# Rounding to fp4 in eight steps instead of four, and a changed order of the stage around it, in an eight-stage transformer kernel on one core

## The chip, the cores and the metric

The kernel runs on one core of one Trainium2 chip. The metric is the device time of one execution in microseconds. PE is TensorE, DVE is VectorE, ACT is ScalarE, POOL is GpSimd, SP is SyncE, which here issues DMAs.

## The reference, cut to what matters

Four layers, each an attention and a feed-forward part, each behind a layer norm, with the result added to x (8 sequences of 512 tokens, width 128). The change is in the feed-forward part of the first layer, in which inputs and weights are rounded to fp4 values, in blocks of 16 with a scale of their own:

```python
_GRID = jnp.array([0.0, 0.5, 1.0, 1.5, 2.0, 3.0, 4.0, 6.0])
_MID = jnp.array([0.25, 0.75, 1.25, 1.75, 2.5, 3.5, 5.0])
def fp4_quant_dequant(x):                      # BLOCK = 16
    xb = x.reshape(shape[:-1] + (shape[-1] // BLOCK, BLOCK))
    scale = jnp.max(jnp.abs(xb), axis=-1, keepdims=True) / 6.0
    scale = jnp.maximum(scale, jnp.float32(1e-12))
    xn = xb / scale
    idx = jnp.searchsorted(_MID, jnp.abs(xn))
    return (_GRID[idx] * jnp.sign(xn) * scale).reshape(shape)
def fp4_linear(x, w):
    return jnp.einsum('bsk,nk->bsn', fp4_quant_dequant(x), fp4_quant_dequant(w))
# inside the stage: x is 128 wide, h is 352 wide
h = silu(fp4_linear(x, w_gate)) * fp4_linear(x, w_up)
return fp4_linear(h, w_down)
```

## The kernel before, in words

X stays in SBUF for the whole kernel, as 8 blocks of 512 tokens (128 partitions, four tiles of 128 x 128). Eight stages follow one another (attention and feed-forward of four layers). Each engine runs its own instruction list, written out by hand, and engines wait for one another by semaphores. A stage begins on every engine when the last block of the stage before is added to X (`stage_starts`). The list of an engine is the order of its work: a wait in it holds back all that is behind it.

The stage of the change is `Fp4Ffn` (lines 798 to 1009). Its rounding is done by `Quantizer` (lines 722 to 795), of which there are three: `q_w` for the weights, once, 1152 elements a partition; `q_x` for the normalised x, 512 elements; `q_h` for the hidden values, 1408 elements (4 tiles of 352). A quantizer works in steps. DVE step 0: maxima of the blocks of 16 (L766), scale (L769), scale made a hair larger (L772), inverse (L775). POOL step 0: v = source times inverse (L789). DVE step 1: the rounding, four instructions (L778 masks out the exponent bits of v, L780 turns them into a constant per element, L782 adds it, L784 subtracts it again and writes bf16). POOL step 1: the rounded values times the scale (L794), into `hq`, `xq` or `wq`.

The stage loops over frames f = -1 to 7, with `nxt` = f + 1 and `later` = f + 2. In a frame PE computes gate and up of block nxt, tile by tile into two banks each (`up`, L864), then transposes hq of block f (L873) and multiplies it with the down weights (`down`, L880), then transposes xq of block later (`turn`, L2296). ACT takes silu of the gate tiles (L913, one buffer) and copies transposed tiles out of PSUM (L907, L926). DVE multiplies up by the gate, tile by tile (`gated`, L949), adds the result of `down` to X (`add`, L955), takes the statistics for the layer norm (L2308, L2313) and does its part of the quantizers. POOL normalises (L2324 epsilon, L2328 centring, L2332 power, L2336 scaling) and does its part of the quantizers. The order on DVE in a full frame is: q_h step 0, statistics of later, add of f - 1, q_h step 1, q_x step 0, gated, q_x step 1. On POOL: q_h step 0, normalising of later, q_h step 1, q_x steps 0 and 1. In the last two frames there is no block later, so no q_x. In frame -1 the first two blocks of x are rounded.

## Time and profile before

| | |
|---|---|
| time, median of 3 runs | 2500.15 us (2499.38 to 2505.76) |
| profiled execution | 2499.38 us, its span 2497.6 us |
| PE busy | 1969.7 us, 79% |
| DVE busy | 1315.3 us, 53% |
| ACT busy | 1009.0 us, 40% |
| POOL busy | 775.0 us, 31% |
| mean granted TensorE clock | 0.885 of full |

Busy times are sums over the whole span, with eight stages of different limits in it. The stage of the change takes about one twelfth of the span, so its limits are to be read in its own stretch. In the rows, L and a number is a line of the kernel; "out<-in" gives the program's names; `f_shared` and `f_own` hold v and the intermediate values of the quantizers, `Pr` holds h and hq, `ctxU` the gate.

### The profile page before, as it was taken

What the parts mean: (1) busy time and instruction counts of PE and PEld (TensorE: products, weight loads), DVE (VectorE), ACT (ScalarE), POOL (GpSimd) and SP (SyncE); (2) the same over time, 40 slices, a digit from 0 to 9 for tenths busy, and PEclk for the clock granted to TensorE, in tenths of its full rate; (3) what the DMA queues carried; (4) which work ended last, traced back from release to release, by engine and by line L of the source; (5) the groups of instructions that cost most, each with busy time, mean ns of one, the idle gap of its engine ahead of it and who ended that gap; (6) DMA issues with size and microseconds to landing.
All of it is one profiled execution on the core that took longest, in us unless ns stands there. A gap on an engine that the chain in (4) does not pass through costs nothing. (4 is left out here: it accounts for less than half of the span.)

```text
span 2497.6 us, 32140 instructions
## 1 busy us (share of the span) xinstructions
PE 1969.7 (79%) x11881; PEld 866.5 (35%) x11881; DVE 1315.3 (53%) x2906; ACT 1009.0 (40%) x1490; POOL 775.0 (31%) x836
## 2 busy tenths in 40 slices
PE   1788888455559989979999967999998457769998
PEld 0233333233325545544444431222222233333343
DVE  0666666277636666731010106888885348934444
ACT  0365665311115555552232212777777222223332
POOL 2376575454431231201010011222220435621110
PEclk9798998677859999989999986999999766779999
DMA  7234222000034234200000013223320100000000
GB/s 180 51 65 84 57 54 50 1 1 0 1 83 81 53 78 77 53 1 0 1 0 0 1 36 68 52 52 81 72 52 1 42 1 0 1 0 9 8 6 13
DMA packets 70371, 91.43 MB, mean 37 GB/s; under 512 B 13356, under 2 KB 63884, under 8 KB 65340
## 3 DMA queue, kind: packets, MB, share of 16 engines
q1 hardware_dynamic: 64648, 84.42, 16.4%
q10 hardware_dynamic: 5568, 4.96, 0.6%
q8 instruction: 95, 1.56, 0.3%
q14 instruction: 60, 0.49, 0.1%
HBM read 49.10 MB, written 39.85 MB: 36 GB/s over the span
## 5 line engine op out<-in xcount | busy, mean ns | idle before, releaser
L508 DVE TENSOR_REDUCE mx<-ps 128x1 f32<-128x512 f32 (+3 forms) x1536 | 765.9, 550 | 369.7 <-PE ps L272 218.6
L418 ACT ACTIVATE Pr<-ps 128x1024 f32<-128x1024 f32 (+3 forms) x768 | 616.2, 811 | 375.2 <-PE ps L249 228.8
L272 PE MATMUL ps<-Kst,Qst 63*128 63x512 bf16 (+3 forms) x1536 | 451.4, 353 | 105.5 <-DMA Kst<-parts_scratch 60.8
L249 PE MATMUL ps<-Qst,Kst 64*128 64x512 bf16 (+3 forms) x1536 | 412.0, 343 | 62.3 <-issue 39.1
L292 PE MATMUL ps<-Pr,V 128*32 128x512 f32 (+3 forms) x3072 | 344.2, 521 | 39.5 <-ACT ctxU L424 28.6
L249 PEld LDWEIGHTS ps<-Qst,Kst 64*128 64x128 bf16 x1536 | 110.5, 95 | 405.8 <-ACT Pr L418 222.7
L2324 POOL TENSOR_TENSOR ve<-mv,eps 128x4 f32<-128x4 f32 x64 | 14.1, 220 | 678.0 <-DVE mv L2313 677.9
L272 PEld LDWEIGHTS ps<-Kst,Qst 63*128 63x128 bf16 x1536 | 123.5, 95 | 247.5 <-DVE mx L508 169.4
L1163 DVE SCALAR_TENSOR_TENSOR f_shared<-ps,w_L_s_w,f_own 128x512 f32<-128x512 f32 x32 | 23.4, 749 | 262.5 <-ACT f_own L1125 227.2
L2296 PE MATMUL ps<-ident,xn 128*128 128x128 f32 x224 | 46.1, 341 | 99.2 <-POOL xn L2336 89.8
L1075 PE MATMUL ps<-f_shared,w_L_h2T 128*128 128x512 f32 x256 | 112.0, 596 | 6.2 <-ACT f_shared L1118 6.2
L1075 PE MATMUL ps<-f_shared,w_L_h1T 128*128 128x512 f32 x256 | 112.0, 595 | 5.6 <-ACT xT L1130 4.8
L864 PE MATMUL ps<-fp_wT,xT 128*128 128x352 f32 x128 | 62.1, 649 | 66.3 <-DVE Pr L949 60.8
L276 PE MATMUL ps<-tri_qk,ident_h 64*128 64x128 bf16 x512 | 109.3, 227 | 0.0
L1644 DVE TENSOR_TENSOR f_shared<-ps,f_shared 128x512 f32<-128x512 f32 x64 | 44.0, 688 | 123.6 <-PE ps L1471 93.6
L292 PEld LDWEIGHTS ps<-Pr,V 128*32 128x32 f32 x3072 | 62.4, 110 | 132.0 <-issue 58.2
L278 PE MATMUL ps<-tri_qk,ident_h 64*128 64x128 bf16 x512 | 107.7, 223 | 0.0
L1190 POOL TENSOR_TENSOR X<-X,ctxU 128x512 f32<-128x512 f32 x8 | 10.1, 1265 | 312.4 <-DVE ctxU L1171 312.4
L254 PE MATMUL ps<-tri_kq,ident_h 64*128 64x128 bf16 x512 | 96.0, 221 | 0.0
L252 PE MATMUL ps<-tri_kq,ident_h 64*128 64x128 bf16 x512 | 95.8, 221 | 0.0
L626 POOL TENSOR_TENSOR rec<-dn,mone 128x16 f32<-128x16 f32 x32 | 92.9, 2904 | 0.0
L1560 ACT ACTIVATE f_shared<-ps 128x512 f32<-128x512 f32 x64 | 38.2, 597 | 133.2 <-PE ps L1468 133.2
(258 smaller groups left out, 3172.4 us busy)
## 6 DMA issues: line engine op xcount, KB each, us to landing
Qst<-parts_scratch SPq DMA_DIRECT2D x48, 384.0 KB, 5.5
Kst<-parts_scratch SPq DMA_DIRECT2D x48, 384.0 KB, 8.5
parts_scratch<-qpart SPq DMA_DIRECT2D x48, 192.0 KB, 2.7
parts_scratch<-kpart SPq DMA_DIRECT2D x48, 192.0 KB, 2.7
parts_scratch<-qpart SPq DMA_DIRECT2D x48, 128.0 KB, 2.6
parts_scratch<-kpart SPq DMA_DIRECT2D x48, 128.0 KB, 2.6
parts_scratch<-qpart SPq DMA_DIRECT2D x48, 64.0 KB, 2.3
parts_scratch<-kpart SPq DMA_DIRECT2D x48, 64.0 KB, 2.3
```

The costliest lines, as they stand in the source:

```text
L249: mm = pe.matmul(out, k.Kst[rows, b.par, 2 * q + tile, P * jt:P * jt + P], k.Qst[rows, b.par, 2 * q + tile, T - W:T], start=True, stop=not ...
L252: pe.matmul(ps[:, 2 * tile + a, 0:P], k.ident_h[rows, 0, :], k.tri_kq[rows, 0, :], start=False, stop=False)
L254: mm = pe.matmul(ps[:, 2 * tile + a, 0:P], k.ident_h[rows, 1, :], k.tri_kq[rows, 1, :], start=False, stop=True)
L272: mm = pe.matmul(ps[:, 4 + a, lo:lo + W], k.Qst[rows, n.par, pair, P * it:P * it + P], k.Kst[rows, n.par, pair, 0:W], start=True, stop=not ...
L276: pe.matmul(ps[:, 4 + a, lo + W - P:lo + W], k.ident_h[end, 0, :], k.tri_qk[end, 0, :], start=False, stop=False)
L278: mm = pe.matmul(ps[:, 4 + a, lo + W - P:lo + W], k.ident_h[end, 1, :], k.tri_qk[end, 1, :], start=False, stop=True)
L292: mm = pe.matmul(ps[32 * a:32 * a + 32, 6, T - W:T], k.V[:, b.par, jt, 4 * q + a, :], k.Pr[:, g % 2, a, 0:W], start=jt == 0, stop=jt == NT ...
L418: act.activation(k.Pr[:, g % 2, 2 * tile:2 * tile + 2, 0:W], ps[:, 2 * tile:2 * tile + 2, 0:W], ACT.Exp).then_inc(self.s_exp.sem, 1)
L508: dve.tensor_reduce(k.mx[:, half, at:at + 1], ps[:, 4 + a, lo:lo + W], AX_X, ALU.max, negate=True).then_inc(self.s_max.sem, 1)
L626: pool.tensor_tensor(k.rec[:, :, :], k.dn2[:, :, :], k.mone[:, 0:1].unsqueeze(2).broadcast_to([P, NT, 4]), ALU.pow) .then_inc(self.s_part. ...
L864: pe.matmul(ps[:, at + t % 2, 0:self.HID], k.xT[:, n.par, P * t:P * t + P], self.wT[:, j, 0:self.HID], start=True, stop=True).then_inc(s.s ...
L1075: mm = pe.matmul(ps[:, at + m, :], w[:, kt, P * m:P * m + P], src[:, kt, :], start=kt == 0, stop=kt == self.KT - 1)
```

## The change

The rounding is done otherwise. Instead of a constant per element made from the exponent bits, v (at most 6 in magnitude) is cut into three parts: c2 is v clamped to -2..2, c4 - c2 with c4 clamped to -4..4, and v - c4. Each part is rounded with a constant of its own, to steps of 0.5, 1 and 2, into bf16, and the three are added in bf16. That makes eight DVE instructions in place of four, one more on POOL (c4 - c2), and a third step of each quantizer. Two more bf16 buffers of the same size are allocated. In `Fp4Ffn` the order on DVE becomes: q_h step 0, statistics, add, q_h step 1, gated, q_h step 2, q_x steps 0, 1, 2. In frame -1 `gated` comes after all steps of q_x for both blocks. On POOL the new q_h step 1 stands ahead of the normalising and step 2 behind it.

```diff
@@ -729,8 +729,7 @@
 
 
     BLOCK = 16
-    EXPONENT = 0x7F800000
-    HALF = 1.5 * 2.0 ** 22
+    HALF, ONE, TWO = (1.5 * 2.0 ** e for e in (22, 23, 24))
 
     def __init__(self, k, name, shape, src, out, at):
 
@@ -738,15 +737,16 @@
         self.s_amax = k.started(f"{name}_amax", 1)
         self.s_scale = k.started(f"{name}_scale", 3)
         self.s_v = k.started(f"{name}_v", 1)
-        self.s_magic = k.started(f"{name}_magic", 2)
-        self.s_raised = k.started(f"{name}_raised", 1)
-        self.s_rounded = k.started(f"{name}_rounded", 1)
+        self.s_cut = k.started(f"{name}_cut", 2)
+        self.s_high = k.started(f"{name}_high", 1)
+        self.s_mid = k.started(f"{name}_mid", 1)
+        self.s_low = k.started(f"{name}_low", 3)
+        self.s_sum = k.started(f"{name}_sum", 2)
         self.s_y = k.started(f"{name}_y", 1)
         a, b, c = shape
         n = a * b * c
-        self.v, self.magic, self.raised = (self.view(f[:, at:at + n]) for f in k.quant_f)
-        self.bits, self.power = (self.view(f[:, at:at + n].bitcast(mybir.dt.int32)) for f in k.quant_f[0:2])
-        self.rounded = self.view(k.quant_b[:, at:at + n])
+        self.v, self.c4, self.c2 = (self.view(f[:, at:at + n]) for f in k.quant_f)
+        self.low, self.high, self.mid = (self.view(f[:, at:at + n]) for f in k.quant_b)
         self.amax, self.scale, self.over, self.inv = \
             (k.sb(f"{name}_{s}", [P, a, b]) for s in ("amax", "scale", "over", "inv"))
 
@@ -760,6 +760,9 @@
     def vector(self, dve, n, step):
         def inc(ins, s):
             ins.then_inc(s.sem, 1)
+
+        def rounded(out, x, big):
+            inc(dve.tensor_scalar(out, x, big, big, ALU.add, ALU.subtract), self.s_low)
 
         if step == 0:
             dve.wait_ge(self.s_y.sem, self.s_y.at(n.plus(-1)))
@@ -775,23 +778,34 @@
             inc(dve.reciprocal(self.inv[:, :, :], self.over[:, :, :]), self.s_scale)
         elif step == 1:
             dve.wait_ge(self.s_v.sem, self.s_v.at(n))
-            inc(dve.tensor_scalar(self.power, self.bits, self.EXPONENT, None, ALU.bitwise_and), self.s_magic)
-            dve.wait_ge(self.s_magic.sem, self.s_magic.at(n, 1))
-            inc(dve.tensor_scalar(self.magic, self.magic, 1.0, self.HALF, ALU.max, ALU.mult), self.s_magic)
-            dve.wait_ge(self.s_magic.sem, self.s_magic.at(n, 2))
-            inc(dve.tensor_tensor(self.raised, self.v, self.magic, ALU.add), self.s_raised)
-            dve.wait_ge(self.s_raised.sem, self.s_raised.at(n))
-            inc(dve.tensor_tensor(self.rounded, self.raised, self.magic, ALU.subtract), self.s_rounded)
+            inc(dve.tensor_scalar(self.c4, self.v, 4.0, -4.0, ALU.min, ALU.max), self.s_cut)
+            inc(dve.tensor_scalar(self.c2, self.v, 2.0, -2.0, ALU.min, ALU.max), self.s_cut)
+            dve.wait_ge(self.s_cut.sem, self.s_cut.at(n))
+            inc(dve.tensor_tensor(self.v, self.v, self.c4, ALU.subtract), self.s_high)
+            rounded(self.low, self.c2, self.HALF)
+            dve.wait_ge(self.s_high.sem, self.s_high.at(n))
+            rounded(self.high, self.v, self.TWO)
+            dve.wait_ge(self.s_low.sem, self.s_low.at(n, 2))
+            inc(dve.tensor_tensor(self.low, self.low, self.high, ALU.add), self.s_sum)
+        elif step == 2:
+            dve.wait_ge(self.s_mid.sem, self.s_mid.at(n))
+            rounded(self.mid, self.c4, self.ONE)
+            dve.wait_ge(self.s_low.sem, self.s_low.at(n))
+            dve.wait_ge(self.s_sum.sem, self.s_sum.at(n, 1))
+            inc(dve.tensor_tensor(self.low, self.low, self.mid, ALU.add), self.s_sum)
 
     def gpsimd(self, pool, n, step, free=None):
         if step == 0:
             pool.wait_ge(self.s_scale.sem, self.s_scale.at(n))
             pool.tensor_tensor(self.v, self.src(n), self.spread(self.inv), ALU.mult).then_inc(self.s_v.sem, 1)
         elif step == 1:
-            pool.wait_ge(self.s_rounded.sem, self.s_rounded.at(n))
+            pool.wait_ge(self.s_high.sem, self.s_high.at(n))
+            pool.tensor_tensor(self.c4, self.c4, self.c2, ALU.subtract).then_inc(self.s_mid.sem, 1)
+        elif step == 2:
+            pool.wait_ge(self.s_sum.sem, self.s_sum.at(n))
             if free is not None:
                 pool.wait_ge(free.sem, free.at(n.plus(-1)))
-            pool.tensor_tensor(self.out(n), self.rounded, self.spread(self.scale), ALU.mult)\
+            pool.tensor_tensor(self.out(n), self.low, self.spread(self.scale), ALU.mult)\
                 .then_inc(self.s_y.sem, 1)
 
 
@@ -933,7 +947,7 @@
         k = self.k
         k.stage_starts(dve, self)
         ps = k.ps
-        for step in range(2):
+        for step in range(3):
             self.q_w.vector(dve, N(None, 0), step)
 
         dve.wait_ge(self.s_w_ps.sem, self.s_w_ps.at(N(None, 0)))
@@ -965,21 +979,25 @@
             nxt, later = f.plus(1), f.plus(2)
             if not f.valid():
                 k.norm_stats(dve, nxt, self)
-                for step in range(2):
+                for step in range(3):
                     quantize(self.q_x, nxt, step)
             if f.valid():
                 quantize(self.q_h, f, 0)
             k.norm_stats(dve, later, self)
             if f.valid():
-                if f.c > 0:
+                if f.i is not None or f.c > 0:
                     add(f.plus(-1))
                 quantize(self.q_h, f, 1)
+            if f.valid() and nxt.valid():
+                gated(nxt)
+            if f.valid():
+                quantize(self.q_h, f, 2)
             if two_ahead(f):
                 quantize(self.q_x, later, 0)
-            if nxt.valid():
+                quantize(self.q_x, later, 1)
+                quantize(self.q_x, later, 2)
+            if not f.valid():
                 gated(nxt)
-            if two_ahead(f):
-                quantize(self.q_x, later, 1)
 
         ahead(dve, frame, 1)
         add(N(None, NB - 1))
@@ -995,16 +1013,18 @@
             nxt, later = f.plus(1), f.plus(2)
             if not f.valid():
                 k.norm_apply(pool, nxt, self, self.q_x.s_v, 2)
-                for step in range(2):
+                for step in range(3):
                     self.q_x.gpsimd(pool, nxt, step, self.s_xnT_ps)
             if f.valid():
                 self.q_h.gpsimd(pool, f, 0)
+                self.q_h.gpsimd(pool, f, 1)
             k.norm_apply(pool, later, self, self.q_x.s_v, 2)
             if f.valid():
-                self.q_h.gpsimd(pool, f, 1, self.s_out_ps)
+                self.q_h.gpsimd(pool, f, 2, self.s_out_ps)
             if two_ahead(f):
                 self.q_x.gpsimd(pool, later, 0)
-                self.q_x.gpsimd(pool, later, 1, self.s_xnT_ps)
+                self.q_x.gpsimd(pool, later, 1)
+                self.q_x.gpsimd(pool, later, 2, self.s_xnT_ps)
 
         ahead(pool, frame)
 
@@ -2140,7 +2160,8 @@
         self.f_shared = sb("f_shared", [P, 8, T])
         self.f_own = sb("f_own", [P, 6, T])
         self.quant_f = [self.tiles(4 * j, 4 * j + 4).rearrange("p a t -> p (a t)") for j in range(3)]
-        self.quant_b = sb("quant_b", [P, 4 * T - P], BF16)
+        quant_b = sb("quant_b", [P, 3, 4 * T - P], BF16)
+        self.quant_b = [quant_b[:, j, :] for j in range(3)]
         self.xT = sb("xT", [P, 2, T])
         self.rest = sb("rest", [P, T])
         self.qpart = sb("qpart", [P, 3, T], BF16)
```

## Rows read from the trace of the kernel before

**Rows 1.** Stretches of the stage: us, busy (instructions) by engine, clock, DMA share, GB/s.

```profile
474.41:506.40 31.99, 10.56 (x29) 6.69 (x29) 16.82 (x37) 5.21 (x9) 10.66 (x9) 0.58 0.00 0
506.40:647.01 140.61, 75.06 (x313) 50.41 (x314) 107.94 (x174) 24.89 (x48) 73.99 (x48) 0.77 0.00 1
647.01:665.34 18.33, 11.56 (x51) 8.02 (x51) 12.89 (x23) 2.50 (x6) 11.27 (x7) 0.81 0.00 0
```

**Rows 2.** Timeline of one full frame: start us, us, engine, line, operation [idle before].

```profile
552.77 1.61 DVE L766 TENSOR_REDUCE fq_h_amax<-Pr 128x88 f32<-128x1408 f32 x1
...
555.67 2.59 POOL L789 TENSOR_TENSOR f_shared<-Pr,fq_h_inv 128x1408 f32<-128x1408 f32 x1 [1.69 <-DVE fq_h_inv L775]
...
558.29 0.89 DVE L778 TENSOR_SCALAR f_shared<-f_shared 128x1408 int32<-128x1408 int32 x1 [0.99 <-POOL f_shared L789]
558.37 1.72 POOL L2328 TENSOR_TENSOR cen<-X,mv 128x512 f32<-128x512 f32 x1
559.22 1.62 DVE L780 TENSOR_SCALAR f_shared<-f_shared 128x1408 f32<-128x1408 f32 x1
...
564.80 0.67 DVE L766 TENSOR_REDUCE fq_x_amax<-xn 128x32 f32<-128x512 f32 x1
564.95 2.58 POOL L794 TENSOR_TENSOR Pr<-quant_b,fq_h_scale 128x1408 f32<-128x1408 bf16 x1 [1.56 <-DVE quant_b L784]
565.50 2.06 DVE L769 TENSOR_SCALAR fq_x_scale<-fq_x_amax 128x32 f32<-128x32 f32 x1
```

**Rows 3.** Timeline of the `gated` tiles in another full frame.

```profile
614.94 0.46 DVE L949 TENSOR_TENSOR Pr<-ps,ctxU 128x352 f32<-128x352 f32 x1
...
615.46 5.06 PE L864 MATMUL ps<-fp_wT,xT 128*128 128x352 f32 x8 [9.46 <-DVE Pr L949]
...
616.00 0.53 DVE L949 TENSOR_TENSOR Pr<-ps,ctxU 128x352 f32<-128x352 f32 x1 [0.59 <-ACT ctxU L913]
...
620.63 0.53 DVE L949 TENSOR_TENSOR Pr<-ps,ctxU 128x352 f32<-128x352 f32 x1 [1.82 <-PE ps L864]
```

**Rows 4.** Two short stretches inside a frame, in the view of stretches.

```profile
545.90:549.50 3.60, 3.57 (x7) 2.23 (x8) 1.05 (x2) 1.01 (x3) 0.74 (x1) 0.60 0.01 2
549.50:555.80 6.30, 5.36 (x42) 4.50 (x40) 5.52 (x11) 2.06 (x4) 1.19 (x2) 1.00 0.00 0
```

**Rows 5.** Single lines: count, duration ns min/median/max, first and last start, forms.

```profile
L782 DVE TENSOR_TENSOR f_own<-f_shared x17: 691/1359/1626, 480.8 to 672.7; 128x512 f32<-128x512 f32 x8, 128x1408 f32<-128x1408 f32 x8, 128x1152 f32<-128x1152 f32 x1
...
L1190 POOL TENSOR_TENSOR X<-X,ctxU x8: 1260/1266/1269, 1175.8 to 1476.8; 128x512 f32<-128x512 f32 x8
...
L1600 DVE CAST Kst<-Kst x2: 218/218/218, 2210.9 to 2211.5; 48x128 bf16<-48x128 f32 x2
```

**Rows 6.** Timeline of the start of the stage: weights, first and second x.

```profile
479.21 0.76 DVE L778 TENSOR_SCALAR f_shared<-f_shared 128x1152 int32<-128x1152 int32 x1 [2.35 <-POOL f_shared L789]
...
483.63 2.14 POOL L794 TENSOR_TENSOR Pr<-quant_b,fq_w_scale 128x1152 f32<-128x1152 bf16 x1 [4.45 <-DVE quant_b L784]
...
490.94 0.43 DVE L778 TENSOR_SCALAR f_shared<-f_shared 128x512 int32<-128x512 int32 x1 [1.23 <-POOL f_shared L789]
...
492.59 0.69 DVE L784 TENSOR_TENSOR quant_b<-f_own,f_shared 128x512 bf16<-128x512 f32 x1
...
494.70 1.04 POOL L2328 TENSOR_TENSOR cen<-X,mv 128x512 f32<-128x512 f32 x1
...
499.44 1.06 POOL L789 TENSOR_TENSOR f_shared<-xn,fq_x_inv 128x512 f32<-128x512 f32 x1 [1.62 <-DVE fq_x_inv L775]
```

**Rows 7.** Timeline of the last frame, up to the last add to X.

```profile
670.27 0.69 DVE L955 TENSOR_TENSOR X<-ps,X 128x512 f32<-128x512 f32 x1 [2.10 <-PE ps L880]
670.88 0.89 DVE L778 TENSOR_SCALAR f_shared<-f_shared 128x1408 int32<-128x1408 int32 x1
...
676.09 2.58 POOL L794 TENSOR_TENSOR Pr<-quant_b,fq_h_scale 128x1408 f32<-128x1408 bf16 x1 [5.25 <-DVE quant_b L784]
...
685.31 0.69 DVE L955 TENSOR_TENSOR X<-ps,X 128x512 f32<-128x512 f32 x1 [9.30 <-PE ps L880]
```

More of the change, by code:

```diff
@@ L997, in frame @@
                 k.norm_apply(pool, nxt, self, self.q_x.s_v, 2)
-                for step in range(2):
+                for step in range(3):
                     self.q_x.gpsimd(pool, nxt, step, self.s_xnT_ps)
```

## The prediction, made before the run

> **What bounds the kernel now.** I read the table of the span first (PE 79% busy, DVE 53%, POOL 31%) and then left it, since the change touches one stage of eight, the fp4 feed-forward. Its stretch comes from the rows of the lines that the diff names. The table of stretches comes next [rows 1]: the stage runs from 474.41 us to 686.00 us, some 212 us. Each stage starts when the last block of the one before is added to X, so what this stage gains or loses is passed on whole. Seen by its loop, it has a start (474.41 to 506.40), six full frames (506.40 to 647.01, mean 23.43 us), a frame without a next-but-one block (18.33) and an end of 20.66, up to the last X add [rows 7]. In the six frames PE is busy 75 of 140.6 us, POOL 74, DVE 108.
>
> Third, the timeline of one full frame [rows 2]. On DVE it begins with the block maxima of h at 552.77; POOL scales h (555.67 to 558.26), DVE rounds it, POOL multiplies the scale back (564.95). The idle time on DVE is one wait for POOL (0.99) and some 4 us inside the four `gated` multiplies [rows 3]. The rest of the frame is DVE instructions one after another. So the chain through DVE, with POOL at two places, sets the frame; PE waits for it (9.46 us in front of its third tile [rows 3]).
>
> The same rows show something that the busy numbers hide: DVE and POOL don't run these instructions at the same time. POOL's centring is issued at 558.37, just inside DVE's 0.89 us instruction that began at 558.29, and takes 1.72 us where 1.04 is its length in the quiet start of the stage [rows 6]. DVE's next one, issued at 559.22, takes 1.62 instead of 0.89 us: it ends 0.75 us after the centring does. A DVE operation on 32 elements takes 2.06 us at 565.50, until POOL's 2.58 us product (from 564.95) is over. Who waits gets in when the holder ends. This concerns DVE instructions whose data all lies in SBUF, with two tensor inputs or as a two-a-cycle scalar operation; reductions, statistics and reads of PSUM pass freely (the maxima at 564.80 took 0.67 us beside that same product).
>
> **Part 1, rounding a block of h (1408 elements).** Removed: two tensor-scalar operations of 0.89 us and two tensor-tensor ones of 1.63 us, 5.0 us undisturbed. Added: c4, c2, low, high and mid, five tensor-scalar operations, one f32 subtract, two bf16 adds. A tensor-scalar costs 0.89 us [rows 2]; that the bf16 output of three of them doesn't slow it is supported by a cast from SBUF to bf16 [rows 5]: 128 elements in 0.218 us. The scalar operations (0.43 at 512, 0.89 at 1408) give 0.51 ns an element and 0.17 fixed, 0.23 for 128; the tensor-tensor ones (0.69, 1.63) give 1.05 ns, 0.29 for 128. The bound above is that rate, 1.63. The subtract costs 1.63 [rows 5]. No row shows an add of two bf16 tensors. The nearest above is the f32 one, 1.63; the nearest below the tensor-scalar, 0.89. Both rows read the same bytes a microsecond (two tensors of 1408 words in 1.63, one in 0.89), and two bf16 tensors are as many bytes as one f32 tensor, so I take 0.89 and keep 1.63 for the range. Sum 5 x 0.89 + 1.63 + 2 x 0.89 = 7.86, that is 2.8 us more on DVE.
>
> POOL gets a new subtract, c4 - c2. Its row for two full f32 tensors is 1.26 us at 512 elements [rows 5]; POOL's scaling, with a broadcast second input, takes 1.06 at 512 [rows 6] and 2.59 at 1408, hence 1.71 ns an element and 0.18 fixed. With the fixed part kept, (1.26 - 0.18)/512 = 2.1 ns, and 1408 elements take 3.14 us. The bound below is 2.59.
>
> The Trainium skill, "VectorE: DVE Perf Modes", its perf-mode tier table, lets a tensor-tensor operation on bf16 in SBUF run at twice the f32 rate; with its formula an estimate is (704 + 151)/0.96 = 0.89 us, the value that the bytes gave. By the nearest row alone the forecast would be 17 us higher; no instruction of this trace shows which.
>
> **Part 2, the order in a full frame.** I lay the instructions of the new frame out from its start at 0, with the distances of [rows 2] and 0.04 us between DVE instructions. Maxima, scales, inverse, statistics and the X add stay where they are. c4 starts at 5.52 (558.29 less 552.77), c2 at 6.45, the subtract at 7.38 to 9.01. Low starts at 9.05 and ends at 9.94. POOL's subtract is released at 9.1, waits for low, and, as the centring does now, goes ahead of DVE's next: it ends at 12.95. High, queued behind it, ends at 13.70. POOL's small epsilon add slips in, and low + high ends near 14.7. Only now can POOL centre and normalise the next-but-one block (until 17.8), hidden under `gated`, which reads PSUM and takes 6.2 us as in [rows 3]: 14.65 to 20.85. Moving `gated` up does not shorten it: from tile to tile it goes PE, ACT, DVE, and PE comes to it out of idleness both before and after (9.46 us now). The clock granted was 0.60 in 545.90 to 549.50, near the lower level of 1.2 GHz, and 1.00 in the busy 6 us behind [rows 4]. Mid and the last add end at 22.62.
>
> Then the next-but-one x (512 elements). Its maxima end at 23.3, the scale waits for POOL's product of h (22.70 to 25.28), the inverse is out at 25.9, POOL's scaling 26.0 to 27.06. Here the old order had `gated` as cover; in the new one DVE stands idle for that 1.1 us. Then c4, c2, subtract, low end at 29.17; POOL's subtract (1.26, less 0.13 of it ahead of the port) 30.30; high 30.6; add, mid, add 31.99, at 0.43 each. The frame is 31.9 us long against 23.43. Check by sums: DVE's own work 19.1 + gaps 1.2 + waits (1.0 for the scaling of h, 3.1 for POOL's subtract, some 4 in `gated`, 1.9, 1.1, 1.1) = 32.4. Six frames: 6 x 8.5 = +51 us.
>
> Behind DVE in this order are PE's transposes. The product of h ends at 25.3 and the down projection needs 6.3 to 6.6 us [rows 4, 7], so X of block f - 1 is ready before DVE asks for it at 35.8. PE stays off the chain in full frames.
>
> **Part 3, start.** The weights (1152 elements) [rows 6]: the four DVE instructions take from 479.21 to 483.63 now. New: low ends at 482.95, POOL's subtract (0.18 + 1152 x 2.1 ns = 2.61) at 485.43, high 486.06, three more of 0.76 to 488.46: +4.9. The first x: 490.94 to 493.28 becomes 490.94 to 495.84: +2.6. The second x is now rounded entirely before the first `gated`: POOL's scaling ends at 500.50, rounding at 505.43, `gated` at 511.6, against 506.40 for the next frame's start now: +5.2. Together +12.7.
>
> **Part 4, last frames.** The frame without x: 22.6 instead of 18.33, +4.2. In the last frame DVE adds X of block 6 before it rounds h; that now begins 4.93 us into the frame [rows 1, 7]. The product of block 6 ends 2.73 us into it and the down projection takes 6.6 us cold: 9.35, +4.4. The rounding itself has nothing over it: 5.2 us now, 11.0 with POOL's 3.14 in it, +5.8. The two extra signals for each quantizer are incremented while the first loads are under way, at no cost; uncovered it would be well under 1 us.
>
> **Sum**: 12.7 + 51 + 4.2 + 10.2 = +78 us. The profiled execution took 2499.38 us (span 2497.6), 0.8 under the median; 2499.4 + 78 = 2577 to 2578 us.
>
> **Rivals.**
> A, the above: 2578, its own range 2569 to 2584 (POOL's subtract at 2.59 gives 7 us less; `gated` was 5.2 to 6.3 long).
> B, DVE keeps the port from low through high to the add, POOL's subtract slides under `gated`. It saves 3.0 us in seven frames: 2557. For it: the gaps between DVE's instructions are 0.04 us. Against it: the centring got in at exactly such a gap in every full frame. The Trainium skill, "SBUF — State Buffer", section on the two sides, calls the pair an exclusive lock held for the whole instruction, which is what the 2.06 us show.
> C, the bf16 adds run at one element a cycle: 2 x 0.74 for h, 2 x 0.27 for x, in eight blocks, and 1.2 for the weights, +17: 2595.
> D, the three tensor-scalar operations that write bf16 run at one element a cycle: +26, 2604. Against it: the cast.
> E, `gated` loses its waits for PE because the matmuls run at the high clock. Tile to tile then costs ACT and DVE only, as from the first to the second tile now: 1.06 us [rows 3], 3.7 in all: 2.5 us less in eight blocks, 2558. Against it: the 9.5 us idle time of PE in front of it stays.
> F, not slower: DVE's own work and not the chain sets the frame, because moving `gated` between rounding and `mid` hides all POOL work and PE's tiles under DVE work. A frame is then 19.1 + 1.2 = 20.3 us: six frames -19, the one behind -3.4; start and end keep their +23, as nothing lies over them. Sum near 0, 2500. It decides once 8.5 of the 12 us of waits in my frame vanish; but the x steps have nothing between them, and `gated` can't start its third tile before its first is stored.
>
> **How the numbers follow.** A 0.58, B 0.13, E 0.10, C 0.11, D 0.04, F 0.03, and 0.01 for faster than F. The predicted time is A's. The range takes A, B, E and C: 2550 to 2597 us; D and F are left out, with the edges of C and B some 0.15. What a measurement can tell from no change is 0.3%, 7.5 us: faster 0.01, same 0.02 (F), slower 0.97.
>
> **What would show each step.** In the new trace: frames of some 32 us; high at about 3.7 us against 0.9 for c4 (A) or both 0.9 (B); bf16 adds at 0.89 or 1.63; POOL's new subtract near 3.1 us, plus up to 0.9 before the port; `gated` still 6 us; a 1.1 us idle on DVE before x is rounded; POOL busy some 17 us a frame; the last frame's X add waiting for PE by 4 us. The prediction is wrong if `gated` shrinks, if POOL's work and DVE's overlap after all, or if PE at a lower clock becomes late for the X add in full frames as well.

## The result, and the profile after

The changed kernel is slower: 2575.51 us median (2574.35 to 2582.4, 4 runs) against 2500.31 us (2499.38 to 2505.76, 4 runs), ratio 1.0308, 95% interval 1.0291 to 1.0325. The forecast was 2578 us with a range of 2550 to 2597.

| | before | after |
|---|---|---|
| span of the profiled execution | 2497.6 us | 2574.6 us |
| PE busy | 1969.7 us | 1994.7 us |
| DVE busy | 1315.3 us | 1376.5 us (68 instructions more) |
| POOL busy | 775.0 us | 814.6 us (17 more) |
| mean granted TensorE clock | 0.885 | 0.867 |

The stage shows where the time went. The view of stretches of the changed kernel, cut at the same events as [rows 1] (maxima of the weights, then of h for blocks 0, 6 and 7, and the end of the last X add); columns as there.

```profile
471.89:514.37 42.48, 12.81 (x33) 7.75 (x33) 25.84 (x50) 5.40 (x10) 17.52 (x13) 0.56 0.00 0
514.37:703.73 189.36, 91.08 (x320) 65.65 (x321) 150.85 (x221) 25.27 (x48) 99.97 (x59) 0.65 0.00 0
703.73:729.54 25.81, 11.31 (x35) 7.40 (x34) 17.74 (x26) 2.45 (x5) 14.40 (x8) 0.70 0.00 0
729.54:762.03 32.49, 16.48 (x72) 14.72 (x72) 14.48 (x14) 3.58 (x6) 8.89 (x3) 0.56 0.00 1
```

| stretch | before | after | difference | forecast |
|---|---|---|---|---|
| start | 31.99 | 42.48 | +10.5 | +12.7 |
| six full frames | 140.61 | 189.36 | +48.8 | +51 |
| frame without x | 18.33 | 25.81 | +7.5 | +4.2 |
| last frame | 20.66 | 32.49 | +11.8 | +10.2 |
| stage | 211.6 | 290.1 | +78.5 | +78 |

The span grew by 77.0 us; the stage in front happened to be 2.5 us shorter in this execution (X was done at 471.86 and not 474.37), and the remaining stages 1 us longer. So the whole loss lies in this one stage, and DVE's share of the span, 53% in both, doesn't show it.

One full frame of the changed kernel, from the timeline (start us, us, engine, line, operation, idle time before it); it answers to [rows 2, 3]. L781, L782 are the two clamps, L784 the subtract, L765 the three roundings, L789 and L795 the sums, L803 POOL's subtract, L963 is `gated`.

```profile
577.43 1.61 DVE L769 TENSOR_REDUCE fq_h_amax<-Pr 128x88 f32<-128x1408 f32 x1
...
582.95 0.89 DVE L781 TENSOR_SCALAR f_shared<-f_shared 128x1408 f32<-128x1408 f32 x1 [0.98 <-POOL f_shared L800]
583.76 0.89 DVE L782 TENSOR_SCALAR f_own<-f_shared 128x1408 f32<-128x1408 f32 x1
584.68 1.62 DVE L784 TENSOR_TENSOR f_shared<-f_shared 128x1408 f32<-128x1408 f32 x1
586.23 0.89 DVE L765 TENSOR_SCALAR quant_b<-f_own 128x1408 bf16<-128x1408 f32 x1
586.39 3.73 POOL L803 TENSOR_TENSOR f_shared<-f_shared,f_own 128x1408 f32<-128x1408 f32 x1 [3.47 <-DVE f_shared L784]
587.03 3.84 DVE L765 TENSOR_SCALAR quant_b<-f_shared 128x1408 bf16<-128x1408 f32 x1
...
590.88 1.04 POOL L2349 TENSOR_TENSOR cen<-X,mv 128x512 f32<-128x512 f32 x1
590.90 1.76 DVE L789 TENSOR_TENSOR quant_b<-quant_b 128x1408 bf16<-128x1408 bf16 x1
...
592.59 0.51 DVE L963 TENSOR_TENSOR Pr<-ps,ctxU 128x352 f32<-128x352 f32 x1
...
598.23 0.52 DVE L963 TENSOR_TENSOR Pr<-ps,ctxU 128x352 f32<-128x352 f32 x1 [1.74 <-PE ps L878]
...
601.11 2.06 DVE L772 TENSOR_SCALAR fq_x_scale<-fq_x_amax 128x32 f32<-128x32 f32 x1
...
604.95 0.43 DVE L781 TENSOR_SCALAR f_shared<-f_shared 128x512 f32<-128x512 f32 x1 [1.17 <-POOL f_shared L800]
...
606.52 1.38 POOL L803 TENSOR_TENSOR f_shared<-f_shared,f_own 128x512 f32<-128x512 f32 x1 [1.60 <-DVE f_shared L784]
606.69 1.49 DVE L765 TENSOR_SCALAR quant_b<-f_shared 128x512 bf16<-128x512 f32 x1
```

Read it from the top. The clamps take 0.89 each, the subtract 1.62, the first rounding 0.89. POOL's subtract is released at 586.39 while that rounding holds the port, runs once it ends (587.12), and is over at 590.12. DVE's second rounding stands from 587.03 to 590.87: 3.84 us for 0.89 us of work. Then the sum takes 1.76 instead of 0.89, as POOL's centring gets the port first. `gated` runs from 592.59 to 598.75. Behind it come the last two h instructions, x's scale (2.06 us, held by POOL's product) and then the open 1.17 us before x is clamped; the same port wait follows in small (1.49 for a rounding of 0.42). The next frame starts at 609.36, 31.93 us after this one; 31.9 had been laid out. Over the six full frames the mean is 31.56 us, and what differs between them is `gated`: 6.16 us here, 5.27 to 6.27 us in the six, 5.80 on the mean.

The prices that no row of before showed, from the groups of instructions of the changed kernel in its stage (busy us in all, mean ns of one):

```profile
L795 DVE TENSOR_TENSOR quant_b<-quant_b 128x1408 bf16<-128x1408 bf16 x8 | 7.1, 892 | 0.3
L765 DVE TENSOR_SCALAR quant_b<-f_own 128x1408 bf16<-128x1408 f32 x8 | 7.1, 886 | 0.0
```

A sum of two bf16 tensors of 1408 elements costs 0.892 us, a rounding from f32 to bf16 0.886: 0.63 ns an element, where the f32 subtract with two inputs takes 1.15 (1.62 us). The prediction had taken 0.89 us for both. The page "VectorE: DVE Perf Modes" of the Trainium skill (perf-mode tier table) lets a sum of two bf16 tensors run at twice the f32 rate; the trace agrees with 0.892 us. A forecast from the nearest row of before (1.63) would have been 17 us higher.

### The profile page after: what moved, and what is told of

It is laid out like the page before. It is cut to its first block and busy times, and to the rows that moved or that the text cites. A ratio compares the mean times of both kernels' runs of the same rounds, so it can differ in the third digit from the quotient of the medians.

```text
span 2574.6 us, 32248 instructions
## 1 busy us (share of the span) xinstructions
PE 1994.7 (77%) x11881; PEld 887.9 (34%) x11881; DVE 1376.5 (53%) x2974; ACT 1010.0 (39%) x1490; POOL 814.6 (32%) x853
## 3 DMA queue, kind: packets, MB, share of 16 engines
q10 hardware_dynamic: 5568, 4.96, 0.6%
```

## Experiments

The stage of each run is measured in its trace, cut as above. The full frames are the mean of six, from one start of the h maxima to the next.

| run | median us | ratio to before, 95% | stage us | full frame us |
|---|---|---|---|---|
| before | 2500.3 | | 211.6 | 23.43 |
| after | 2575.5 | 1.0291 to 1.0325 | 290.1 | 31.56 |
| order only | 2503.3 | 0.9990 to 1.0019 | 211.9 | 22.95 |
| rounding only | 2569.0 | 1.0252 to 1.0290 | 277.6 | 31.02 |
| subtract under `gated` | 2551.7 | 1.0167 to 1.0226 | 262.8 | 28.22 |
| subtract on DVE | 2571.7 | 1.0261 to 1.0296 | 280.7 | 30.71 |
| PE kept busy, too short | 2574.6 | 1.0277 to 1.0318 | 290.0 | 31.64 |
| two scale buffers | 2578.6 | 1.0297 to 1.0327 | 290.3 | 31.64 |
| old rounding, interleaved | 2478.2 | 0.9893 to 0.9927 | 187.7 | 19.41 |
| new rounding, interleaved | 2524.5 | 1.0079 to 1.0110 | 235.8 | 25.11 |
| PE kept busy, longer | 2554.9 | 1.0196 to 1.0229 | 273.1 | 30.04 |
| no subtract | 2549.9 | 1.0166 to 1.0202 | 259.6 | 28.40 |

Before stood at 2499.7 to 2504.4 us in these comparisons. The stage is the cleaner measure: the stages behind it took 1808 to 1822 us in the profiled executions, though no edit touches them. And even the same instructions differ a little from trace to trace: the start took 42.48 us after the change and 43.48 in the two kernels that keep PE busy, which start with the same instructions, since `gated` took 5.27 us there in the one and 6.27 in the others. A difference of 1 us between two stages is therefore not read as an effect. The edits of "order only" and "old rounding, interleaved" are made to the kernel before, all others to the changed kernel ("new rounding, interleaved" has the subtract on DVE as well).

### Order only

```diff
                 quantize(self.q_h, f, 1)
+            if f.valid() and nxt.valid():
+                gated(nxt)
             if two_ahead(f):
                 quantize(self.q_x, later, 0)
-            if nxt.valid():
-                gated(nxt)
-            if two_ahead(f):
                 quantize(self.q_x, later, 1)
+            if not f.valid():
+                gated(nxt)
```

> The rounding in four instructions, as before, in the new order of DVE (gated ahead of both x steps). Theory (the cost is the rounding's, not the order's): the product of h on POOL, which held a scale operation of DVE up by 1.9 us, now lies under gated; in exchange 1.1 us of waiting for POOL's scaling of x lies open. A full frame goes from 23.43 to about 23.2 us, the start of the stage grows by 1.7 us: 2500 us, ratio to before 0.998 to 1.002. Rival (the open wait in the x steps is what the order costs, in every frame, and more than it gives back): 24.5 us and more a frame, 2507 us or more.

Measured 2503.28 us, ratio 1.0005; a full frame of 22.95 us. The timeline of DVE in this kernel, x's scale and the first rounding instruction behind it:

```profile
570.65 0.18 DVE L769 TENSOR_SCALAR fq_x_scale<-fq_x_amax 128x32 f32<-128x32 f32 x1
...
572.61 0.43 DVE L778 TENSOR_SCALAR f_shared<-f_shared 128x512 int32<-128x512 int32 x1 [1.17 <-POOL f_shared L789]
```

The scale takes 0.18 us where it took 2.06 [rows 2], since POOL's product now lies under `gated`, and 1.17 us of waiting lies open: the two sides of the exchange, 0.5 us a frame in favour. The start of the stage is 1.7 us longer, as expected, and the last frame 2.4 us (23.10 against 20.66); the full frames give back 2.9 and the frame behind them 0.9. With the old rounding the order costs nothing: 211.9 us for the stage against 211.6.

### Rounding only

```diff
                 quantize(self.q_h, f, 1)
-            if f.valid() and nxt.valid():
-                gated(nxt)
-            if f.valid():
                 quantize(self.q_h, f, 2)
             if two_ahead(f):
                 quantize(self.q_x, later, 0)
-                quantize(self.q_x, later, 1)
-                quantize(self.q_x, later, 2)
-            if not f.valid():
-                gated(nxt)
+            if nxt.valid():
+                gated(nxt)
+            if two_ahead(f):
+                quantize(self.q_x, later, 1)
+                quantize(self.q_x, later, 2)
```

> The new rounding in eight instructions and one on POOL, in the old order of DVE: both h steps, x step 0, gated, x steps 1 and 2. Theory (the rounding alone makes the loss): DVE waits in the h steps for POOL's subtract and normalising, then for the normalised x; a full frame of about 32 us, 2570 to 2580 us. Rival (the new order is half of the loss, the rounding costs only the 4.3 us a frame of DVE work that it adds): 27.7 us a frame, about 2535 us.

Measured 2568.99 us, 31.02 us a frame, a little under what was expected. The rounding alone makes 66 of the 78.5 us of the stage. The new order, which cost nothing with the old rounding, costs 12.6 us of the stage on top of the new one (290.1 against 277.6; 6.5 us in the medians): 7.7 of them in the last two frames, where h's last steps and POOL's product now come behind `gated` and the down projection of block 6 later with them, 3.2 in the full frames and 1.6 in the start. DVE's timeline of the kernel with the rounding only shows the same held rounding (3.84 us), and the normalised x that comes late because POOL's subtract stands in front of it:

```profile
647.88 3.84 DVE L765 TENSOR_SCALAR quant_b<-f_shared 128x1408 bf16<-128x1408 f32 x1
...
656.18 0.69 DVE L769 TENSOR_REDUCE fq_x_amax<-xn 128x32 f32<-128x512 f32 x1 [0.93 <-POOL xn L2355]
```

### Subtract under `gated`

```diff
             inc(dve.tensor_tensor(self.v, self.v, self.c4, ALU.subtract), self.s_high)
+        elif step == 2:
             rounded(self.low, self.c2, self.HALF)
             dve.wait_ge(self.s_high.sem, self.s_high.at(n))
             rounded(self.high, self.v, self.TWO)
             dve.wait_ge(self.s_low.sem, self.s_low.at(n, 2))
             inc(dve.tensor_tensor(self.low, self.low, self.high, ALU.add), self.s_sum)
-        elif step == 2:
             dve.wait_ge(self.s_mid.sem, self.s_mid.at(n))
```

> The changed kernel with low, high and their sum moved behind gated, into the third step, so that POOL's subtract of h runs while DVE works from PSUM. Same instructions, another order. Theory (DVE's high waits 3 us for the port that POOL's subtract holds): the subtract takes about 3.0 us with nothing in front of it, high takes 0.9 instead of 3.8 us in the h blocks, a frame of 28.2 us, some 3.3 us less in seven frames: 2552 us. Rival (what counts is that POOL has one more instruction, or DVE's own work): no change, 2575 us.

Measured 2551.67 us, 28.22 us a frame. The timeline of a full frame of this kernel: first `gated` tile, POOL's subtract, last tile, and the rounding that was held before.

```profile
640.07 0.52 DVE L963 TENSOR_TENSOR Pr<-ps,ctxU 128x352 f32<-128x352 f32 x1
640.23 3.17 POOL L803 TENSOR_TENSOR f_shared<-f_shared,f_own 128x1408 f32<-128x1408 f32 x1 [3.47 <-DVE f_shared L784]
...
644.93 0.52 DVE L963 TENSOR_TENSOR Pr<-ps,ctxU 128x352 f32<-128x352 f32 x1 [1.82 <-PE ps L878]
...
646.18 1.72 DVE L765 TENSOR_SCALAR quant_b<-f_shared 128x1408 bf16<-128x1408 f32 x1
```

The same instructions in another order are 24 us faster, six times 3.34 us in the full frames. PE has little part in these 3.34: `gated` took 5.63 us on the mean, against 5.80. The last two frames are 8.3 us shorter together, and there PE's clock has a part, as is shown below. The subtract takes 3.17 us beside reads of PSUM (3.14 had been worked out). Not all of the wait is gone: the rounding still takes 1.72 us, as POOL's normalising now reaches into it.

### Subtract on DVE

```diff
             rounded(self.high, self.v, self.TWO)
+            inc(dve.tensor_tensor(self.c4, self.c4, self.c2, ALU.subtract), self.s_mid)
...
-            pool.wait_ge(self.s_high.sem, self.s_high.at(n))
-            pool.tensor_tensor(self.c4, self.c4, self.c2, ALU.subtract).then_inc(self.s_mid.sem, 1)
+            pass
```

> The changed kernel with c4 - c2 on DVE instead of POOL. Theory (DVE stands still for as long as the subtract lasts wherever it runs): DVE gets 1.63 us of work a block of h and 0.69 a block of x, loses the 3 us and 1.1 us of waiting, and gets back about 1.5 us of port waits from POOL's normalising, which then falls beside the rounding: a frame shorter by 0.5 to 1 us, 2568 to 2572 us. Rival 1 (DVE's own work sets the frame): longer by 1.6 us a frame, 2585 us. Rival 2 (all port waits were the subtract's): shorter by 2.5 us a frame, 2556 us.

Measured 2571.68 us, a frame 0.85 us shorter than in the changed kernel. Its timeline shows where the gain goes: POOL's centring, and two DVE instructions of 0.89 us of work that now wait for the normalising instead. `gated` took 6.27 us on the mean in this run, against 5.80, so the gain without that would be some 1.3 us.

```profile
641.79 1.72 POOL L2349 TENSOR_TENSOR cen<-X,mv 128x512 f32<-128x512 f32 x1
642.53 1.73 DVE L782 TENSOR_SCALAR f_own<-f_shared 128x1408 f32<-128x1408 f32 x1
...
645.84 1.73 DVE L765 TENSOR_SCALAR quant_b<-f_own 128x1408 bf16<-128x1408 f32 x1
```

### Two scale buffers

```diff
+        self.scales = [k.sb(f"{name}_scale{j}", [P, a, b]) for j in range(2)]
...
         if step == 0:
-            dve.wait_ge(self.s_y.sem, self.s_y.at(n.plus(-1)))
...
         elif step == 1:
             dve.wait_ge(self.s_v.sem, self.s_v.at(n))
+            dve.wait_ge(self.s_y.sem, self.s_y.at(n.plus(-1)))
```

The inverse is formed in place, to make room for the second scale buffer.

> The changed kernel with two scale buffers, so that the maxima of a block need not wait for POOL's product of the block before; the wait stands ahead of the rounding instead. In the changed kernel the last block's maxima waited 2.76 us for it. Theory (PE's down projection of the block before ends later still and hides this): the maxima start 2.8 us earlier, the X add of the last but one block where it did, the stage stays 290 us, 2573 to 2577 us. Rival (the wait was part of the loss): the stage shorter by 2.8 us, 2572 us.

Measured 2578.58 us, 1.6 above what was expected, with a stage of 290.3 us, as in the changed kernel (290.1). DVE's timeline of this kernel, last maxima and the X add behind them:

```profile
727.35 1.61 DVE L770 TENSOR_REDUCE fq_h_amax<-Pr 128x88 f32<-128x1408 f32 x1
...
738.54 0.69 DVE L971 TENSOR_TENSOR X<-ps,X 128x512 f32<-128x512 f32 x1 [7.41 <-PE ps L896]
```

The maxima no longer wait, and the X add waits 7.41 us for PE instead of 5.95 in the changed kernel, whose row stands in the next section. The wait was hidden; PE's down projection is what the last frame hangs on.

### PE kept busy, first too short, then longer

The remarks in this cut name the numbers of the second run; the cut holds both.

```diff
+        def warm(times):
+            for _ in range(times):
+                pe.matmul(ps[:, self.HT, :], k.ident_b[:, :], k.qpart[:, 0, :], start=True, stop=True)
...
             for t in range(NT):
+                if t == 2 and n.c > 0:
+                    warm(20)                       # 36 in the longer one
...
         def down(n):
+            warm(8 if n.c < NB - 1 else 28)        # 21 and 58
             pe.wait_ge(self.q_h.s_y.sem, self.q_h.s_y.at(n))
```

> The changed kernel with PE kept busy while it waits: 20 matmuls of 128x512 bf16 whose result nobody reads before the third tile of up, 8 before the transposes of a block (28 before the last). In the changed kernel the same down projection took 8.9 us at a granted clock of 0.53 where an order with a different idle pattern took 6.6 us at 0.75, and gated took 6.2 us at 0.58. Theory (the missing part of the forecast is PE's clock): gated falls to 4 to 5 us, the last two down projections to 6 us each: 2555 to 2562 us, and the last but one X add comes some 6.5 us after POOL's product instead of 8.9. Rival (the added matmuls only queue in front of the needed ones, or the clock does not follow): 2575 us or more.

Measured 2574.64 us: no gain, and not the 2555 to 2562 us of the theory. The timeline of a full frame of this kernel and a stretch of it (columns as in [rows 1]) show that it doesn't test the theory. The 20 matmuls end some 4 us before the first `gated` tile lets PE go on, and the matmuls behind take 4.96 us as in the changed kernel, at a granted clock of 0.52.

```profile
650.08 4.48 PE L874 MATMUL ps<-qpart,ident_b 128*128 128x512 bf16 x20
...
658.42 0.51 DVE L970 TENSOR_TENSOR Pr<-ps,ctxU 128x352 f32<-128x352 f32 x1
...
658.99 4.96 PE L884 MATMUL ps<-fp_wT,xT 128*128 128x352 f32 x8 [4.43 <-DVE Pr L970]
```

```profile
658.90:663.90 5.00, 4.91 (x9) 2.77 (x10) 1.08 (x3) 1.39 (x3) 1.51 (x2) 0.52 0.00 0
```

The second run has enough of them to reach nearly to the end of each wait.

> As the run that kept PE busy, with more of the unread matmuls, since there they ended 4.4 us before the third tile of up and 3.4 to 7.9 us before the transposes, and the clock was low again: 36, 21 and, before the last block, 58 of them, 0.224 us each when PE is warm. Theory (the forecast's missing microseconds are PE's clock): gated 4 to 5 us instead of 6.2, the last two down projections 6 to 6.6 instead of 8.9 and 9.1 us; 6 x 1.5 + 1.5 + 2 x 2.5 = 15 us less, 2555 to 2562 us. Rival (filling the waits does not raise the clock, or costs as much as it gives): 2570 us or more.

Measured 2554.87 us, 20 us less than the changed kernel. The timeline of a full frame and three stretches (`gated`, the last two down projections) of this kernel:

```profile
650.87 0.51 DVE L970 TENSOR_TENSOR Pr<-ps,ctxU 128x352 f32<-128x352 f32 x1
...
651.44 2.63 PE L884 MATMUL ps<-fp_wT,xT 128*128 128x352 f32 x8 [1.24 <-DVE Pr L970]
...
654.20 0.53 DVE L970 TENSOR_TENSOR Pr<-ps,ctxU 128x352 f32<-128x352 f32 x1 [0.59 <-ACT ctxU L934]
```

```profile
650.80:654.80 4.00, 3.36 (x13) 1.94 (x14) 2.23 (x6) 1.39 (x3) 2.06 (x2) 1.00 0.00 0
718.40:724.20 5.80, 4.82 (x38) 4.22 (x39) 2.82 (x5) 1.68 (x3) 2.59 (x1) 1.00 0.01 3
738.00:743.70 5.70, 4.70 (x36) 4.03 (x36) 0.03 (x1) 1.68 (x3) 0.00 (x0) 1.00 0.00 0
```

`gated` takes 3.86 us instead of 5.80, the down projections 5.7 us each. The granted clock is 1.00 in all three. The first full frame stayed at 32.04 us: there the 36 matmuls ended 4.5 us before the third tile, and its matmuls took 5.06 us. The five behind it are 29.63 us each. The stage is 17 us shorter (273.1 against 290.1): 9.1 in the full frames, 2.3 in the frame behind and 6.6 in the last, less 1.0 in the start. The rest of the 20 us lies outside of the stage. So PE's clock costs the changed kernel some 17 us, with PE itself off the chain for most of it: it is on it between the `gated` tiles and in the last two down projections.

### Both roundings with the x steps between the `gated` tiles

```diff
+            if nxt.valid():
+                gated(nxt, [0])
+            if x:
+                quantize(self.q_x, later, "maxima")
+            if nxt.valid():
+                gated(nxt, [1])
+            if x:
+                quantize(self.q_x, later, "inverse")
+            if nxt.valid():
+                gated(nxt, [2])
+            if x:
+                quantize(self.q_x, later, 1)       # and 2, in the new rounding
+            if nxt.valid():
+                gated(nxt, [3])
```

`x` is true while there is a block later. Step 0 of the quantizer is cut in two, maxima, and scale with inverse. The rest of x's and h's steps stay in one piece; in the new rounding the subtract is on DVE, as above.

> The kernel before, with the x steps put between the four gated tiles: tile 0, maxima of x, tile 1, scale and inverse, tile 2, rounding of x, tile 3. Theory (DVE's chain sets the frame, and some 4 us of it are waits between the tiles): a frame of 19.5 to 20 us against 23.43, 2477 to 2482 us, ratio to before 0.991 to 0.993. Rival (PE's chain of up, down and turn takes over once DVE no longer sets the frame): 22 us a frame, 2492 us.

Measured 2478.24 us, ratio 0.991. The tiles, PE's matmuls between them and x's scale in the timeline of a full frame of this kernel:

```profile
574.98 0.51 DVE L950 TENSOR_TENSOR Pr<-ps,ctxU 128x352 f32<-128x352 f32 x1
...
575.54 5.06 PE L865 MATMUL ps<-fp_wT,xT 128*128 128x352 f32 x8 [5.40 <-DVE Pr L950]
...
576.08 0.53 DVE L950 TENSOR_TENSOR Pr<-ps,ctxU 128x352 f32<-128x352 f32 x1
...
576.52 1.24 DVE L770 TENSOR_SCALAR fq_x_scale<-fq_x_amax 128x32 f32<-128x32 f32 x1
...
578.37 0.53 DVE L950 TENSOR_TENSOR Pr<-ps,ctxU 128x352 f32<-128x352 f32 x1
...
581.79 0.52 DVE L950 TENSOR_TENSOR Pr<-ps,ctxU 128x352 f32<-128x352 f32 x1
```

No tile waits for PE any more: the four tiles, with x's steps between them, take 7.33 us (574.98 to 582.31), and the eight matmuls of PE lie under them, at 5.06 us as slow as in [rows 3]. A frame is 19.41 us. This is the one version here that is faster than the kernel before.

> The changed rounding with c4 - c2 on DVE, both h steps in one piece, and the x steps between the gated tiles as in the other kernel of this call. Theory (with no work left on POOL inside the rounding, only DVE's own work and the port waits count): a frame of 26 us against 31.56, 2540 us, still 1.6% above before, as the rounding itself adds 4.3 us of DVE work and 2.3 of subtract a frame. Rival (an order can win all of it back): 2510 us or less.

Measured 2524.51 us, 25.11 us a frame: 16 us better than expected. The frames make 5 of the 16 (25.11 against 26); rounding instructions without a wait between them start some 0.1 us closer together than had been laid out. The rest lies in the start and the last two frames, for which the expectation named no figures. It is still 1% behind before and 1.9% behind the old rounding in the same arrangement (5.70 us a frame).

### No subtract

```diff
-            dve.wait_ge(self.s_mid.sem, self.s_mid.at(n))
             rounded(self.mid, self.c4, self.ONE)
...
-            pool.wait_ge(self.s_high.sem, self.s_high.at(n))
-            pool.tensor_tensor(self.c4, self.c4, self.c2, ALU.subtract).then_inc(self.s_mid.sem, 1)
+            pass
```

> The changed kernel with c4 - c2 left out: the middle part is rounded from c4 itself, so the output is another. Theory (a full frame is 8.1 us longer than before for two reasons, DVE's additional work with the open waits, and POOL's subtract with the port that it holds): without it 2.4 us less in the h steps (3.0 and 0.9 us of port waits go, 1.5 us come back from POOL's normalising) and 1.1 less in the x steps, a frame of 28.0 us, 2550 us. Rival 1 (the subtract is the whole loss): 2505 us. Rival 2 (it is under other work): 2575 us.

Measured 2549.85 us, 28.40 us a frame. With this the 8.1 us a frame can be laid out in steps: the order with the old rounding -0.5 (22.95 less 23.43), the rounding without its subtract +5.4 (28.40 less 22.95), POOL's subtract +3.2 (31.56 less 28.40). The DVE work in the prediction (2.8 for h, and 1.5 for x at its prices) had given 4.3 for the middle step. The trace shows what the other 1.1 is made of. The row of x's scale in a full frame of this kernel:

```profile
645.96 2.06 DVE L772 TENSOR_SCALAR fq_x_scale<-fq_x_amax 128x32 f32<-128x32 f32 x1
```

It takes 2.06 us again, where it took 0.18 with the order only: h's last two instructions now stand behind `gated`, so POOL's product comes behind it too and holds x's scale. That is +1.9; as an estimate, six places where a DVE instruction starts before the end of the one in front, at 0.12 us each, give 0.7 of it back. So this part is neither the order's nor the rounding's alone.

## Why the prediction was right, and which step of it missed

The measured time is 2575.5 us against a sum of 2578. Not every term came out.

**Chain and port: held.** DVE with POOL at two places sets the frame; a frame of 31.56 us against 31.9 laid out. Who waits gets the port when the holder ends: the second rounding took 3.84 us (3.72 laid out), and putting the subtract beside `gated` gave back 3.34 us a full frame. The page "SBUF — State Buffer" of the Trainium skill, section on the two sides, has the loser block fully for the whole instruction. The trace agrees: 3.84 us for 0.89 us of work. Rival B would have shown 0.89 there and is out.

**Prices: held.** POOL's subtract 3.17 us undisturbed against 3.14, bf16 sums and roundings 0.89. Rivals C and D are out.

**The full frame: right to 0.4 us, with small errors that offset.** The first sum was to end near 14.7, with only POOL's epsilon add in front of it; the centring got in too, and it ended at 15.2 (592.66 less 577.43). Against that, DVE instructions with no wait between them start some 0.08 us before the recorded end of the one in front (583.76 against 582.95 + 0.89), where the prediction had put 0.04 us behind it; with three such places in each of the three roundings of the start, 0.12 each, this is 1.1 of the start's -2.2 us, and `gated` is 0.9: 5.3 us there and not 6.2. In the frame that is shown the two errors offset (31.93 against 31.9). The mean is 0.4 us less because `gated` took 5.80 us on the mean and not 6.2, so PE was faster in some of these frames than in the row it was priced by; in the start it was luck, as other traces of the same start have 6.27.

**Part 4 missed.** "The down projection takes 6.6 us cold": that row was no cold one. Its stretch, in the kernel before, had a granted clock of 0.76. The X adds and products of the changed kernel's last two frames, from its timeline, and three stretches of down projections, the first of the kernel before:

```profile
726.86 2.58 POOL L808 TENSOR_TENSOR Pr<-quant_b,fq_h_scale 128x1408 f32<-128x1408 bf16 x1 [5.91 <-DVE quant_b L795]
...
729.54 1.62 DVE L769 TENSOR_REDUCE fq_h_amax<-Pr 128x88 f32<-128x1408 f32 x1 [2.76 <-POOL Pr L808]
...
738.33 0.69 DVE L969 TENSOR_TENSOR X<-ps,X 128x512 f32<-128x512 f32 x1 [5.95 <-PE ps L894]
...
761.34 0.69 DVE L969 TENSOR_TENSOR X<-ps,X 128x512 f32<-128x512 f32 x1 [11.84 <-PE ps L894]
```

```profile
678.70:685.30 6.60, 5.87 (x36) 5.04 (x36) 0.00 (x0) 1.79 (x3) 0.00 (x0) 0.76 0.01 2
729.50:738.40 8.90, 8.11 (x36) 7.28 (x36) 2.80 (x5) 1.79 (x3) 2.59 (x1) 0.53 0.00 0
752.20:761.40 9.20, 8.41 (x36) 7.48 (x36) 0.06 (x1) 1.79 (x3) 0.00 (x0) 0.50 0.01 2
```

From the end of POOL's product (729.44) to the X add 8.9 us pass, and 9.1 in the last frame, at a granted clock of 0.53 and 0.50, the lower level of 1.2 GHz. That is 2.3 us too little in a term that the sum had, and 2.5 us in one that it did not have at all, the last projection, which it left at its old length. The order with the subtract under `gated` took 6.6 us for the same work at 0.75:

```profile
709.90:716.70 6.80, 5.86 (x36) 5.04 (x36) 2.84 (x5) 1.79 (x3) 2.64 (x2) 0.75 0.00 0
730.40:737.10 6.70, 5.86 (x36) 5.04 (x36) 0.04 (x1) 1.79 (x3) 0.02 (x1) 0.75 0.01 2
```

and with PE kept busy 5.7 at 1.00. Why the clock was 0.75 in the one order and 0.50 in the other was not tried. The prediction had named a late PE as a way to be wrong, for the full frames; there the X add never waited (idle 0 in front of it), and it was the last two frames that paid. The second thing that Part 4 did not see is the 2.76 us wait of the last maxima for POOL's product of the block before: the old order had `gated` over it. The run with two scale buffers shows that it costs nothing, as PE comes later still.

**Rival E did not come, but its size was right.** `gated` at the high clock was to take 3.7 us and took 3.86. Only added matmuls brought it there; without them, and with the tiles in one piece, its shortest in any of these traces is 4.95 us.

**Rival F is out** by the frame of 31.56 us; but its core, that the waits inside `gated` can be hidden, is what the interleaved kernels do, with the x steps between the tiles and not behind them. There the old rounding gains 4.0 us a frame.

The near hit of the sum is in part luck: the last two frames came out 4.9 us longer than forecast (+19.3 against +14.4; PE's clock makes 4.8 of it), and the start and the full frames 4.4 us shorter (2.2 each). PE's clock is most of it on both sides, and the sum had priced each term with PE in it by one row.

## What to carry to other kernels

Where DVE and POOL both work from SBUF, lay their instructions out on one line and not on two: the length of POOL's instruction is also DVE's wait, and a DVE stretch that reads PSUM is the place to put it. A chain across engines inside a loop (here PE, ACT, DVE for each tile) is best filled with other DVE work between its links; here that gained 21.5 us with PE at the low clock. Price a PE term by rows with the granted clock that the new order will have, not by the nearest row in time.

## What the runs showed of the hardware that was not expected

PE's clock made 17 us of a stage of 290 in which PE is busy less than half of the time (131.7 us): matmuls that nobody reads, 36, 21 and 58 of them in its waits, bought that back. Fewer of them, ending 4 us before the wait was over, bought nothing: the matmuls behind ran at a granted clock of 0.52.

POOL's power operation on 4 elements and small epsilon add lengthen too beside DVE instructions from SBUF (1.65 against 1.01 us, and 0.84 against 0.20): even tiny POOL instructions wait for the port.
